# Two-layer attention and experts kernel: the last output projection rewritten (transposes from the output rows, bias on GpSimd, stores by quads)

## The chip, the core and the metric

One core of a Trainium2 chip runs the whole program. The metric is the device time in microseconds (us) from start to end of one execution; the result is the median of several executions, and one further execution is recorded by the hardware profiler.

## What is computed

The input x has 4 sequences of 1024 rows with 128 features, that is 4096 rows. Two layers follow one another. Each normalises x, runs an attention block and a mixture of experts (8 experts, the best two per row) on the normalised rows, and adds both to x. For this change only the end of the second layer's attention matters:

```python
att = softmax(masked scores)                      # 16 heads of 8 features, causal
y = att @ v
y = y.transpose(0, 2, 1, 3).reshape(B, T, C)      # 4096 rows of 128
y = y @ o_w.T + o_b                               # the output projection, with its bias
...
x = x + attention(xn) + experts(xn)
```

So the result is x plus the projected rows, plus the bias o_b in every row, plus the experts' rows. The four terms are added in float32, and sums may be taken in any order.

## The kernel before, in words

Rows are handled in 32 tiles of 128 rows (`NT = 32`), 8 tiles to a sequence (`TB = 8`). X (`[128, 32, 128]`) stays in SBUF during the whole program and is both the residual and the place where the result is summed. All work of an engine is one written-out order of instructions per engine, and semaphores tie the orders together.

The second attention runs 16 groups (`NG`): 4 sequences by 4 groups of 4 heads. A group has 10 slots (`NS`) of scores; each slot's scores are made by TensorE, exponentiated by ScalarE (lines 1464 and 1466) and multiplied into the values by TensorE (line 1355). At the end of a group ScalarE copies the summed values out of PSUM (`copy_oT`, line 1474), TensorE turns them into rows (`turn_out`, line 1366), and VectorE divides them by the softmax sums (`outputs`, lines 1584 and 1586) into `y_rows(b)`: a buffer of its own for sequence 0, and the place of the normalised rows XN for the other three. So when the last group ends, the output rows of the first three sequences and three quarters of the columns of the fourth are already there. One matter of order: PSUM banks 0 to 5 are handed out in pairs, in turn, to the scores and the small uses (`PLACE`, `banks_of`); `aux_free` counts the small uses that are done, and `N_AUX` is all of them, the last being the output rows of the last group. `exp1_done` counts the exponentials, `N_SCORES` in all.

Between groups 4 and 5 (`MOE_AT = 5`) stand the second layer's experts: 71 tiles of slots, matrix products by TensorE (lines 511, 522, 534, 536), with VectorE and ScalarE moving data between them. GpSimd sends the rows to their slots ahead of that by indirect DMAs (line 348), splits the latent rows of later groups (lines 1688 and 1690), and after the experts brings the experts' rows back, two tiles at a time, by indirect DMAs (line 363); VectorE adds them to X (`first_row`, line 1592, and `second_row`, line 1597) among the attention's later groups. The experts of the first layer are made in the same way, but there GpSimd also multiplies two halves of a hidden tile (line 333) for each of the 71 tiles.

The output projection comes last and handles quads of 4 tiles, 8 of them:

- ScalarE copies a quad of `y_rows` to a fixed buffer (`fix`, line 1508, `y_fixed`, two buffers), since TensorE runs the middle quads in a loop with register offsets.
- TensorE transposes the 4 tiles (`turn`, line 1423) into PSUM.
- ScalarE copies the transposed quad to SBUF (`copy_yT`, line 1514).
- TensorE multiplies it by the weights (`product`, line 1431).
- VectorE adds the bias from PSUM into a buffer (line 1712, `o_tmp`), and then that buffer into X (line 1715).
- The queue of SyncE stores a sequence (8 tiles, 512 KB) when its two quads are in X (line 1800).

All of it waits for `aux_free` at `N_AUX`, that is for the last group's output rows. The last group's own work on TensorE comes ahead of it in that engine's order:

```python
values(NG - 1, NS - 1)
turn_out(NG - 1)
project_out_pe(pe)
```

Of the kernel before, what the change touches and what calls it, by code (L numbers as in the profile page):

```python
# [29 lines left out]
P = 128  # L30
D = 128
# [51 lines left out]
def two_layers(nc, a, out):  # L83
    with ExitStack() as ctx:
# [102 lines left out]
        y_fixed, yT, o_tmp = [carve(2 * 4 * P).rearrange("p (k i c) -> p k i c", k=2, i=4) for _ in range(3)]  # L187
# [904 lines left out]
        def combine(dve, l, m, k, tiles):  # L1092
# [9 lines left out]
            for t in range(tiles):  # L1102
# [8 lines left out]
        (x_att1, aux_full, aux_free, lt_hi_done, score_done, exp1_done, pv1_done, oT_ready, max_ready, y_done, y_ready,  # L1111
         y_t, yT_ready, o_done, chain1, hm_ready, const1, passed_pe, lt_made, lt_copied, lt_split) = (
            S(n) for n in ("x_att1 aux_full aux_free lt_hi_done score_done exp1_done pv1_done oT_ready max_ready y_done "
                           "y_ready y_t yT_ready o_done chain1 hm_ready const1 passed_pe "
# [139 lines left out]
        def attention1_pe(pe):  # L1254
# [156 lines left out]
            turn_out(NG - 1)  # L1411
            project_out_pe(pe)

        def project_out_pe(pe):
            pe.wait_ge(exp1_done, N_SCORES)
            pe.wait_ge(aux_free, N_AUX)

            def turn(n, k):
                pe.wait_ge(y_ready, n + 1)
                if not known_below(n, 2):  # L1420
                    pe.wait_ge(yT_ready, n - 1)
                for i in range(4):
                    mm = pe.transpose(PS[:, k, i * P:(i + 1) * P], y_fixed[:, k, i, :], ident[:])
                mm.then_inc(y_t, 1)

            def product(n, k):
                pe.wait_ge(yT_ready, n + 1)
                if not known_below(n, 2):
                    pe.wait_ge(y_done, n - 1)
                for i in range(4):  # L1430
                    mm = pe.matmul(PS[:, 2 + k, i * P:(i + 1) * P], yT[:, k, i, :], ow[:], start=True, stop=True)
                mm.then_inc(o_done, 1)

            def step(n, k):
                if not known(n, NT // 4 - 1):
                    turn(n + 1, 1 - k)
                product(n, k)
            turn(0, 0)
            tile_loop(pe, 0, NT // 4, step, unroll=2)
# [62 lines left out]
        def project_out_act(act):  # L1502
            act.wait_ge(aux_free, N_AUX)

            def fix(n, k):
                if not known_below(n, 2):
                    act.wait_ge(y_t, n - 1)
                act.activation(y_fixed[:, k, :, :], y_rows(n // 2)[:, 4 * (n % 2):4 * (n % 2) + 4, :], ACT.Copy).then_inc(y_ready, 1)

            def copy_yT(n, k):  # L1510
                act.wait_ge(y_t, n + 1)
                if not known_below(n, 2):
                    act.wait_ge(o_done, n - 1)
                act.activation(yT[:, k, :, :].rearrange("p i c -> p (i c)"), PS[:, k, :], ACT.Copy).then_inc(yT_ready, 1)

            def step(n, k):
                if not (isinstance(n, int) and n >= NT // 4 - 2):
                    fix(n + 2, k)
                copy_yT(n, k)
            fix(0, 0)  # L1520
            fix(1, 1)
            for n in range(NT // 4):
                step(n, n % 2)
# [5 lines left out]
        def attention1_dve(dve):  # L1529
# [60 lines left out]
            def first_row(n, b):  # L1590
                dve.wait_ge(L[1]["gathered"][b], 32 * (n // 2 + 1))
# [91 lines left out]
        def attention1_pool(pool):  # L1683

            def split(q, half):
# [5 lines left out]
                                   ALU.subtract).then_inc(lt_split, 1)  # L1691
            scattered = 0
            for q in range(NG):
                for x in range(NS):
# [3 lines left out]
                    if (1, 7) <= (q, x) and scattered < NT:  # L1698
                        scatter_pool(pool, 1, scattered, scattered + 1)
                        scattered += 1  # L1700
                    if (q, x) in GATHERS:
# [3 lines left out]
        def project_out_dve(dve):  # L1705
            dve.wait_ge(L[1]["gat_used"], NT)

            def step(n, k):
                dve.wait_ge(o_done, n + 1)
                if not known_below(n, 2):  # L1710
                    dve.wait_ge(x_att1, n - 1)
                dve.tensor_tensor(o_tmp[:, k, :, :], PS[:, 2 + k, :].rearrange("p (i c) -> p i c", i=4),
# [205 lines left out]
```

## Time and profile before

| what | us |
|---|---|
| median of 3 runs | 1300.08 (1299.8 to 1300.88) |
| the profiled execution, its own time | 1299.15 |
| its span, first to last instruction | 1297.4 |
| TensorE busy in the span | 1147.4 |
| VectorE busy | 857.9 |
| ScalarE busy | 698.0 |
| GpSimd busy | 434.6 |

In the rows, PE is TensorE's matrix work, PEld its loading of the stationary operand, DVE VectorE, ACT ScalarE, POOL GpSimd and SP SyncE. "L1355" is line 1355 of the kernel. All starts are counted from the span's start. Busy times of different engines overlap, so they don't add up to the span; what sets the end is the chain of work that ended last.

### The profile page before, as it was taken

Reading aid. Unit: us, or ns where it says so; the run is one execution under the profiler, and the core shown is the slowest. Engines: PE = TensorE matmul, PEld = TensorE weight load, DVE = VectorE, ACT = ScalarE, POOL = GpSimd, SP = SyncE. Lnnn points to the kernel's source line nnn. Section 1 sums busy time; section 2 is a strip of 40 time slices with the busy share of each in tenths; the row PEclk is TensorE's granted clock in tenths of the full one; section 3 lists DMA queues with packets and bytes.
Section 4 is the critical chain, followed back from the end, with each engine's and each line's share of the span. In section 5 each row is a group of like instructions: output and inputs, shape, how many; then the busy total and the mean of one; then the engine's idle time right before and its main releaser. Section 6 shows DMA issues by size and latency. Waiting matters only on the chain.

```text
span 1297.4 us, 33343 instructions
## 1 busy us (share of the span) xinstructions
PE 1147.4 (88%) x11723; PEld 689.4 (53%) x11724; DVE 857.9 (66%) x1680; ACT 698.0 (54%) x1247; POOL 434.6 (33%) x401
## 2 busy tenths in 40 slices
PE   4767869999899475999998999999999999999997
PEld 4545647777576352444443677764444444444445
DVE  6855547877567587887775666666666666766733
ACT  3545446666544351555665455555555555555554
POOL 1057744444367410117675000002212334334320
PEclk9889979999899795999999999999999999999999
DMA  9613112111112200001311122210000000000002
GB/s 283 267 61 114 48 51 57 57 55 56 34 43 52 71 1 1 2 2 57 89 51 44 54 63 61 63 39 10 4 8 11 11 10 18 15 14 18 14 22 65
DMA packets 66259, 64.80 MB, mean 50 GB/s; under 512 B 11984, under 2 KB 57624, under 8 KB 66032
## 3 DMA queue, kind: packets, MB, share of 16 engines
q1 hardware_dynamic: 55632, 37.16, 9.7%
q0 software_dynamic: 10528, 26.23, 6.3%
q8 instruction: 73, 1.20, 0.4%
q14 instruction: 26, 0.21, 0.1%
HBM read 33.86 MB, written 29.23 MB: 49 GB/s over the span
## 4 chain that ended last, share of the span: by engine, by line
PE 67%; DVE 11%; issue 8%; POOL 7%; ACT 3%; DMA 2%; DVEq 1%; SPq 0%; ACTq 0%; POOLq 0%
PE PS L1333 19%; PE PS L1355 11%; PE PS L511 10%; POOL slots_in L348 6%; PE PS L1297 5%; PE PS L534 4%; PE PS L522 4%; DVE maxima L1546 4%; PE PS L536 2%; ACT arena L1464 2%; PE PS L1339 2%; PE PS L1304 1%; PE PS L499 1%; PE PS L1366 1%; PE PS L448 1%
## 5 line engine op out<-in xcount | busy, mean ns | idle before, releaser
L1546 DVE TENSOR_REDUCE maxima<-PS 128x2 f32<-128x1024 f32 (+1 forms) x256 | 294.8, 1158 | 154.1 <-PE PS L1304 98.0
L1464 ACT ACTIVATE arena<-PS 128x1024 f32<-128x1024 f32 x256 | 261.9, 1024 | 235.8 <-PE PS L1333 122.9
L1333 PE MATMUL PS<-arena 64*128 64x512 f16 (+3 forms) x2304 | 252.6, 325 | 14.4 <-ACT arena L1464 9.9
L1333 PEld LDWEIGHTS PS<-arena 64*128 64x128 f16 x2304 | 87.2, 94 | 158.5 <-issue 89.9
L511 PE MATMUL PS<-weights,xeT 128*128 x852 | 165.4, 331 | 4.0 <-ACT xeT L662 0.6
L1688 POOL CAST arena<-arena 128x1024 f16<-128x1024 f32 x29 | 30.7, 1057 | 410.4 <-ACT arena L1452 410.4
L348 POOL DMA_INDIRECT slots_in<-XN,slot x128 | 135.7, 1060 | 90.1 <-issue 47.1
L1355 PE MATMUL PS<-arena 128*32 128x512 f32 (+3 forms) x1536 | 157.0, 496 | 1.2 <-ACT arena L1464 0.9
L1297 PE MATMUL PS<-arena 64*128 64x512 f16 (+3 forms) x768 | 124.2, 334 | 12.4 <-DVE maxima L1546 6.0
L1333 PE MATMUL PS<-arena,shift_unit 64*128 64x512 f16 (+3 forms) x768 | 125.4, 323 | 0.0
L333 POOL TENSOR_TENSOR arena<-arena 128x408 f32<-128x408 f32 x71 | 74.6, 1051 | 96.8 <-DVE arena L1028 96.8
L511 PEld LDWEIGHTS PS<-weights,xeT 128*128 128x128 f16 x852 | 81.7, 98 | 44.7 <-issue 13.3
L534 PE MATMUL PS<-weights,arena 103*128 (+1 forms) x497 | 99.2, 275 | 7.1 <-DVE ye L1056 5.3
L363 POOL DMA_INDIRECT gat<-slots_out,slot x64 | 61.1, 954 | 120.0 <-DVE X L1597 107.7
L1028 DVE TENSOR_TENSOR arena<-PS,arena 128x816 f32<-128x816 f32 x71 | 71.5, 1007 | 44.5 <-PE PS L511 37.5
L1048 DVE TENSOR_TENSOR arena<-PS,arena 102x512 f16<-102x512 f32 (+1 forms) x142 | 88.2, 621 | 4.1 <-ACT arena L683 2.7
L536 PE MATMUL PS<-weights,arena 102*128 (+1 forms) x497 | 90.8, 220 | 0.0
L627 ACT ACTIVATE arena<-PS,nmax 128x1024 f32<-128x1024 f32 x32 | 35.6, 1114 | 91.2 <-DVE rden L977 67.8
L522 PE MATMUL PS<-ident,arena 128*102 128x128 f32 (+1 forms) x497 | 78.2, 274 | 0.2 <-DVE arena L1036 0.2
L683 ACT ACTIVATE arena<-PS 102x512 f16<-102x512 f32 (+1 forms) x142 | 76.0, 535 | 2.8 <-PE PS L522 2.4
L363 POOL DMA_INDIRECT arena<-slots_out,slot x64 | 61.1, 955 | 38.5 <-issue 17.7
L669 ACT ACTIVATE arena<-PS 128x352 f32<-128x352 f32 x71 | 33.0, 464 | 69.6 <-PE PS L511 69.6
(184 smaller groups left out, 1992.7 us busy)
## 6 DMA issues: line engine op xcount, KB each, us to landing
slots_in<-gat POOLq DMA_DIRECT2D x2, 4608.0 KB, 21.3
xe<-slots_in SPq DMA_DIRECT2D x142, 64.0 KB, 1.8
slots_out<-ye SPq DMA_DIRECT2D x142, 64.0 KB, 1.5
arena<-in_w_in SPq DMA_DIRECT2D x4, 816.0 KB
arena<-in_b_in SPq DMA_DIRECT2D x1, 3264.0 KB, 17.2
arena<-in_w SPq DMA_DIRECT2D x4, 704.0 KB, 4.1
X<-in_x SPq DMA_DIRECT2D x4, 512.0 KB, 6.5
slots_in<-XN,slot POOLq DMA_INDIRECT x128, 2.2
```

Of the source, the lines that this page charges most:

```text
L348: pool.indirect_dma_start(out=slots_in[l], out_offset=bass.IndirectOffsetOnAxis(ap=slot[l][c][:, n:n + 1], axis=0), in_=XH[:, n, :], in_of ...
L363: pool.indirect_dma_start(out=gathered_rows[l][:, 2 * (n % buffers) + c, :], out_offset=None, in_=slots_out[l], in_offset=bass.IndirectOff ...
L511: mm = pe.matmul(PS[:, 2 * k + c, 0:FW], xeT_parts[:, k, x, :], w_in_parts[l][w][:, bass.ds(e, 1), c * FW:(c + 1) * FW], start=((x, w) == ...
L522: mm = pe.transpose(PS[0:m, 5 + 2 * k, c * P:(c + 1) * P], hid[:, k, f:f + m], ident[:])
L534: pe.matmul(bank, hidT[0:with_bias, k, 0, c, :], w_dn_parts[l][0:with_bias, bass.ds(e, 1), c, :], start=(c == 0), stop=False)
L536: mm = pe.matmul(bank[:, D:2 * D], hidT[0:m, k, 1, c, :], w_dn_parts[l][0:m, bass.ds(e, 1), c, 0:D], start=False, stop=(c == len(chunks) - 1))
L1048: dve.tensor_tensor(hidT[0:rows, k, 1, :, :].rearrange("p a b -> p (a b)"), PS[0:rows, 5 + 2 * k, 0:cols], hidT[0:rows, k, 0, :, :].rearra ...
L1297: mm = pe.matmul(PS[:, first + half, at_col:at_col + width], lt_hi[rows, q % 2, i // 4, m, (i % 4) * P:(i % 4 + 1) * P], lat_hi[rows, b * ...
L1333: mm = pe.matmul(PS[:, first + half, at_col:at_col + width], left[rows, keys] if t < 3 else left[rows, :], right[rows, q % 2, c, m, querie ...
L1355: mm = pe.matmul(PS[32 * h:32 * h + 32, 6 + c, 512 - width:512], v_flat[:, v0:v0 + 32], prob1[:, x % 2, h, at_col:at_col + width], start=( ...
L1464: act.activation(prob1[:, x % 2, 2 * n:2 * n + 2, :], banks, ACT.Exp, scale=RANK ** -0.5).then_inc(exp1_done, 1)
L1546: dve.tensor_reduce(maxima1[:, q % 2, :, m, column], banks[:, :, 0:width], AX.X, ALU.max).then_inc(aux_free, 1)
```

## The change

- TensorE's part of the projection is written out for all 8 quads, so that `turn` reads `y_rows` directly; the buffer `y_fixed` and ScalarE's copies into it (line 1508) are gone.
- The turns of quads 0 and 1 stand ahead of the last group's `turn_out` in TensorE's order; after it, product n is followed by turn n + 2. Only from quad 6 on is the last group's output waited for. The banks are the two pairs that `turn_out` doesn't use.
- The bias is added to X by GpSimd, two tiles at a time, 16 instructions, after its last indirect DMA of the sending (in the slot before group 5) and after the first product of the second experts. `first_row` waits for it.
- VectorE adds the product from PSUM straight to X, one instruction a quad in place of two; `o_tmp` is gone.
- The result is stored by quads (256 KB), 8 stores in place of 4.

```diff
--- before.py
+++ after.py
@@ -184,7 +184,8 @@
         gat0 = carve(8 * D).rearrange("p (i d) -> p i d", d=D)
 
         at[0] = 0
-        y_fixed, yT, o_tmp = [carve(2 * 4 * P).rearrange("p (k i c) -> p k i c", k=2, i=4) for _ in range(3)]
+        yT = carve(2 * 4 * P).rearrange("p (k i c) -> p k i c", k=2, i=4)
+        at[0] = 2 * 4 * F1 + 256
         lt_full = carve(2 * 512).rearrange("p (m t) -> p m t", m=2)
         at[0] = 0
         staged.append([carve(4 * F1) for _ in range(2)])
...
@@ -1408,35 +1409,43 @@
                     for use in small_uses(q, x):
                         small(use)
             values(NG - 1, NS - 1)
-            turn_out(NG - 1)
-            project_out_pe(pe)
-
-        def project_out_pe(pe):
+            project_out_pe(pe, turn_out)
+
+        NQ = NT // 4
+        OUT_FIRST = 2 * (PLACE["output", NG - 1] % 3)
+
+        def out_bank(kind, k):
+
+            return PS[:, (OUT_FIRST + 2 + 2 * kind + k) % 6, :]
+
+        def project_out_pe(pe, turn_out):
             pe.wait_ge(exp1_done, N_SCORES)
-            pe.wait_ge(aux_free, N_AUX)
+            pe.wait_ge(aux_free, N_AUX - 1)
 
             def turn(n, k):
-                pe.wait_ge(y_ready, n + 1)
-                if not known_below(n, 2):
+                if n >= 2:
                     pe.wait_ge(yT_ready, n - 1)
+                if n == NQ - 2:
+                    pe.wait_ge(aux_free, N_AUX)
                 for i in range(4):
-                    mm = pe.transpose(PS[:, k, i * P:(i + 1) * P], y_fixed[:, k, i, :], ident[:])
+                    mm = pe.transpose(out_bank(0, k)[:, i * P:(i + 1) * P], y_rows(n // 2)[:, 4 * (n % 2) + i, :], ident[:])
                 mm.then_inc(y_t, 1)
 
             def product(n, k):
                 pe.wait_ge(yT_ready, n + 1)
-                if not known_below(n, 2):
-                    pe.wait_ge(y_done, n - 1)
+                if n >= 2:
+                    pe.wait_ge(x_att1, n - 1)
                 for i in range(4):
-                    mm = pe.matmul(PS[:, 2 + k, i * P:(i + 1) * P], yT[:, k, i, :], ow[:], start=True, stop=True)
+                    mm = pe.matmul(out_bank(1, k)[:, i * P:(i + 1) * P], yT[:, k, i, :], ow[:], start=True, stop=True)
                 mm.then_inc(o_done, 1)
 
-            def step(n, k):
-                if not known(n, NT // 4 - 1):
-                    turn(n + 1, 1 - k)
-                product(n, k)
             turn(0, 0)
-            tile_loop(pe, 0, NT // 4, step, unroll=2)
+            turn(1, 1)
+            turn_out(NG - 1)
+            for n in range(NQ):
+                product(n, n % 2)
+                if n + 2 < NQ:
+                    turn(n + 2, n % 2)
 
 
         def attention1_act(act):
@@ -1500,27 +1509,13 @@
             project_out_act(act)
 
         def project_out_act(act):
-            act.wait_ge(aux_free, N_AUX)
-
-            def fix(n, k):
-                if not known_below(n, 2):
-                    act.wait_ge(y_t, n - 1)
-                act.activation(y_fixed[:, k, :, :], y_rows(n // 2)[:, 4 * (n % 2):4 * (n % 2) + 4, :], ACT.Copy).then_inc(y_ready, 1)
-
-            def copy_yT(n, k):
+            act.wait_ge(exp1_done, N_SCORES)
+            for n in range(NQ):
+                k = n % 2
                 act.wait_ge(y_t, n + 1)
-                if not known_below(n, 2):
+                if n >= 2:
                     act.wait_ge(o_done, n - 1)
-                act.activation(yT[:, k, :, :].rearrange("p i c -> p (i c)"), PS[:, k, :], ACT.Copy).then_inc(yT_ready, 1)
-
-            def step(n, k):
-                if not (isinstance(n, int) and n >= NT // 4 - 2):
-                    fix(n + 2, k)
-                copy_yT(n, k)
-            fix(0, 0)
-            fix(1, 1)
-            for n in range(NT // 4):
-                step(n, n % 2)
+                act.activation(yT[:, k, :, :].rearrange("p i c -> p (i c)"), out_bank(0, k), ACT.Copy).then_inc(yT_ready, 1)
 
 
         LATENTS = [use for use in ORDER if use[0] == "latent"]
@@ -1588,6 +1583,7 @@
                     o4[:, :, :, 0:HD], rden1[:].unsqueeze(3).to_broadcast([P, TB, HG, HD]), ALU.mult).then_inc(aux_free, 1)
 
             def first_row(n, b):
+                dve.wait_ge(biased, n // 2 + 1)
                 dve.wait_ge(L[1]["gathered"][b], 32 * (n // 2 + 1))
                 dve.scalar_tensor_tensor(out=X[:, n:n + 1, :], in0=gat[:, 2 * b:2 * b + 1, :], scalar=w_top[1][0][:, n:n + 1],
                                          in1=X[:, n:n + 1, :], op0=ALU.mult, op1=ALU.add).then_inc(L[1]["half_sum"], 1)
@@ -1689,6 +1685,10 @@
                 pool.wait_ge(lt_split, 2 * n - 1)
                 pool.tensor_tensor(lt_lo[:, q % 2, half, :, :], lt_full, lt_hi[:, q % 2, half, :, :],
                                    ALU.subtract).then_inc(lt_split, 1)
+            def add_bias(n):
+                two = slice(2 * n, 2 * n + 2)
+                pool.tensor_tensor(X[:, two, :], X[:, two, :], ob[:].unsqueeze(1).to_broadcast([P, 2, D]),
+                                   ALU.add).then_inc(biased, 1)
             scattered = 0
             for q in range(NG):
                 for x in range(NS):
@@ -1698,23 +1698,24 @@
                     if (1, 7) <= (q, x) and scattered < NT:
                         scatter_pool(pool, 1, scattered, scattered + 1)
                         scattered += 1
+                    if (q, x) == (MOE_AT - 1, NS - 1):
+                        for n in range(scattered, NT):
+                            scatter_pool(pool, 1, n, n + 1)
+                        scattered = NT
+                        pool.wait_ge(L[1]["up_done"], 1)
+                        for n in range(NT // 2):
+                            add_bias(n)
                     if (q, x) in GATHERS:
                         n = GATHERS[q, x]
                         gather_pool(pool, 1, n, n + 2)
 
         def project_out_dve(dve):
             dve.wait_ge(L[1]["gat_used"], NT)
-
-            def step(n, k):
+            for n in range(NQ):
                 dve.wait_ge(o_done, n + 1)
-                if not known_below(n, 2):
-                    dve.wait_ge(x_att1, n - 1)
-                dve.tensor_tensor(o_tmp[:, k, :, :], PS[:, 2 + k, :].rearrange("p (i c) -> p i c", i=4),
-                                  ob[:].unsqueeze(1).to_broadcast([P, 4, D]), ALU.add).then_inc(y_done, 1)
-                dve.wait_ge(y_done, n + 1)
-                dve.tensor_tensor(X[:, bass.ds(4 * n, 4), :], X[:, bass.ds(4 * n, 4), :], o_tmp[:, k, :, :],
+                four = slice(4 * n, 4 * n + 4)
+                dve.tensor_tensor(X[:, four, :], X[:, four, :], out_bank(1, n % 2).rearrange("p (i c) -> p i c", i=4),
                                   ALU.add).then_inc(x_att1, 1)
-            tile_loop(dve, 0, NT // 4, step, unroll=2)
 
 
         def stage_sp(sp, l, r):
@@ -1795,11 +1796,11 @@
             stage_sp(sp, 1, 0)
             stage_sp(sp, 1, 1)
             attention1_sp(sp)
-            for b in range(BATCH):
-                sp.wait_ge(x_att1, TB // 4 * (b + 1))
-                sp.dma_start(out[b * SEQ:(b + 1) * SEQ, :].rearrange("(n p) d -> p n d", p=P),
-                             X[:, b * TB:(b + 1) * TB, :]).then_inc(S("stored"), 16)
-            sp.wait_ge(S("stored"), 16 * BATCH)
+            for n in range(NQ):
+                sp.wait_ge(x_att1, n + 1)
+                sp.dma_start(out[4 * n * P:4 * (n + 1) * P, :].rearrange("(n p) d -> p n d", p=P),
+                             X[:, 4 * n:4 * n + 4, :]).then_inc(S("stored"), 16)
+            sp.wait_ge(S("stored"), 16 * NQ)
 
         @block.gpsimd
         def _(pool):
```

## Rows read from the trace of the kernel before

**Rows 1.** Head of the profile's page.
```profile
span 1297.4 us, 33343 instructions
```

**Rows 2.** Chain that ended last, from 1274 us: start, length, what it was.
```profile
1273.88 0.26 PE PS L1355 x4
...
1274.16 0.61 ACT arena L1474
...
1274.90 1.08 PE PS L1366 x8
...
1276.01 0.37 DVE rden L1584
...
1277.63 1.01 PE PS L1423 x4
...
1281.61 0.44 PE PS L1423 x4
1282.04 0.89 PE PS L1431 x8
...
1284.61 0.70 DVE arena L1712
...
1293.01 0.69 DVE X L1715
```

**Rows 3.** Windows: stretch, length, busy by engine, granted clock (PEclk), DMA share, GB/s.
```profile
920.00:960.00 40.00, 38.23 (x499) 17.68 (x495) 26.73 (x36) 22.87 (x24) 10.16 (x8) 1.00 0.03 9
...
1276.00:1277.60 1.60, 0.00 (x0) 0.00 (x0) 0.78 (x2) 0.74 (x2) 0.00 (x0) 1.00 0.00 0
...
1279.80:1280.60 0.80, 0.77 (x3) 0.77 (x4) 0.00 (x0) 0.80 (x2) 0.00 (x0) 0.50 0.00 0
...
1284.20:1291.50 7.30, 6.94 (x59) 6.40 (x57) 5.98 (x10) 3.76 (x7) 0.00 (x0) 1.00 0.48 145
...
1291.50:1294.00 2.50, 0.00 (x0) 0.00 (x0) 2.13 (x4) 0.00 (x0) 0.00 (x0) 1.00 0.74 210
```

**Rows 4.** Groups by line, 1274.2 to 1297: busy, mean ns, idle before.
```profile
L1431 PEld LDWEIGHTS PS<-ow,arena 128*128 128x128 f32 x64 | 8.4, 205 | 1.6 <-ACT arena L1514 1.2 <-issue 0.4
L1712 DVE TENSOR_TENSOR arena<-PS,ob 128x512 f32<-128x512 f32 x8 | 5.5, 686 | 5.0 <-PE PS L1431 4.9
...
L1514 ACT ACTIVATE arena<-PS 128x512 f32<-128x512 f32 x8 | 4.7, 586 | 1.2 <-PE PS L1423 1.2
```

**Rows 5.** Timeline: start, length, engine, line, what.
```profile
984.25 1.23 DVE L1546 TENSOR_REDUCE maxima<-PS 128x2 f32<-128x1024 f32 x1 [0.70 <-PE PS L1304]
985.39 0.20 DVE L1575 COPY shiftT<-PS 32x128 f16<-32x128 f16 x1
...
1253.17 0.42 DVE L1586 TENSOR_TENSOR XN<-PS,rden 128x256 f32<-128x256 f32 x1
...
1283.05 0.68 DVE L1712 TENSOR_TENSOR arena<-PS,ob 128x512 f32<-128x512 f32 x1
```

**Rows 6.** DMA issues: count, KB each, median us from issue to landing.
```profile
slots_out<-ye SPq DMA_DIRECT2D x142, 64.0 KB, 1.5
...
out<-X SPq DMA_DIRECT2D x4, 512.0 KB, 3.2
```

**Rows 7.** Groups of GpSimd over the whole span: busy, mean ns, idle before.
```profile
L333 POOL TENSOR_TENSOR arena<-arena 128x408 f32<-128x408 f32 x71 | 74.6, 1051 | 96.8 <-DVE arena L1028 96.8
L1690 POOL TENSOR_TENSOR arena<-arena 128x1024 f16<-128x1024 f32 x29 | 61.7, 2128 | 2.4
```

**Rows 8.** Waits in the second experts, 720 to 880: total us, times, longest.
```profile
POOL arena L1688 <- ACT arena L1452: 164.9, 1, 164.9
```

**Rows 9.** One VectorE line in the first experts (240 to 340), then in the second (720 to 880).
```profile
L1048 DVE TENSOR_TENSOR arena<-PS,arena 102x512 f16<-102x512 f32 x43 | 29.7, 691 | 0.9
...
L1048 DVE TENSOR_TENSOR arena<-PS,arena 128x384 f16<-128x384 f32 x70 | 38.6, 552 | 0.5 <-ACT arena L683 0.5
```

**Rows 10.** Line 1592, the first half of adding the experts' rows: shortest, median, longest ns, first and last start.
```profile
L1592 DVE SCALAR_TENSOR_TENSOR X<-gat,w_top,X x32: 330/344/352, 915.0 to 1260.7; 128x128 f32<-128x128 f32 x32
```

More of the change, by code:

```diff
@@ L1105, in combine @@
                                          in1=X[:, one, :], op0=ALU.mult, op1=ALU.add).then_inc(s["gat_used"], 1)
-        (x_att1, aux_full, aux_free, lt_hi_done, score_done, exp1_done, pv1_done, oT_ready, max_ready, y_done, y_ready,
+        (x_att1, aux_full, aux_free, lt_hi_done, score_done, exp1_done, pv1_done, oT_ready, max_ready, biased,
          y_t, yT_ready, o_done, chain1, hm_ready, const1, passed_pe, lt_made, lt_copied, lt_split) = (
-            S(n) for n in ("x_att1 aux_full aux_free lt_hi_done score_done exp1_done pv1_done oT_ready max_ready y_done "
-                           "y_ready y_t yT_ready o_done chain1 hm_ready const1 passed_pe "
+            S(n) for n in ("x_att1 aux_full aux_free lt_hi_done score_done exp1_done pv1_done oT_ready max_ready biased "
+                           "y_t yT_ready o_done chain1 hm_ready const1 passed_pe "
                            "lt_made lt_copied lt_split").split())
```

## The prediction, made before the changed kernel ran

> **What bounds the kernel now.** I read the page's head first for the span, 1297.40 us [rows 1], and then the chain of waits from the place where the change sits. The last group's values end at 1274.14 (1273.88 + 0.26), and from there to the span's end, 23.26 us, the chain passes from engine to engine [rows 2]: ScalarE's copy, the turn of the last group, VectorE's division, and (after ScalarE's copy into the fixed buffer) only at 1277.63 the first transpose of the projection. Everything in this stretch is on the path, since nothing else is left to do.
>
> The windows say where else it could count: in the groups of attention behind the experts TensorE is busy for 38.23 of 40 us, VectorE for 26.73 [rows 3], so there work taken from or given to another engine counts little.
>
> Three things are to be seen in the tail. First, the projection waits for the last group's output, although seven of its eight quads don't need the end of it: TensorE has no work from 1276.00 to 1277.60. Second, the granted clock falls after that gap. It is 1.00 through the gap and 0.50 from 1279.80 to 1280.60 [rows 3], that is 1.2 instead of 2.4 GHz, and four transposes take 1.01 us where the next take 0.44 [rows 2]. Third, from 1284.6 on VectorE is the pace. Its two additions cost 0.69 and 0.69 us a quad [rows 2, 4], and from 1284.61, when it begins the third quad's, to 1293.70 it finishes six quads: 9.09 / 6 = 1.51 us each. TensorE needs 0.44 for a turn and 0.89 for a product [rows 2], so 1.33.
>
> **The change part by part.** The tail is worked out from 1274.14.
>
> *TensorE's work, now written without a gap.* Eight turns by 0.44 are 3.52; the last group's turn is 1.08; eight products by 0.89 are 7.12 [rows 2]. The sum is 11.72, and TensorE ends at 1285.86. What each piece waits for must be there in time:
> - Turns 0 and 1 read sequence 0 and wait for the last but one output, written at 1253.17 + 0.42 [rows 5], and for exponentials already used. They take 0.88 us from 1274.14 on, while ScalarE's copy for the last turn runs until 1274.77 [rows 2]. So the last turn starts at 1275.02, not 1274.90; the 0.12 is within the sum.
> - ScalarE then copies quads 0 and 1, 0.59 us each [rows 4], to 1275.95; product 0 starts at 1276.10.
> - From there product n, turn n + 2 alternate: a turned quad has the 0.89 us of the product between to be copied in 0.59. This leaves 0.30 for two semaphore hops; the hop from TensorE to VectorE takes about 0.12 (products end at 1282.93, VectorE starts at 1283.05 [rows 2, 5]), so 0.06 is over. It is tight, and I come back to it.
> - VectorE's division for the last group (1276.01 to about 1276.83 in the old order) ends long before turn 6, at about 1282, wants it.
>
> *Issue.* Of TensorE's weight loads in the projection 0.4 us in all waited for nothing but issue [rows 4]. I add that 0.4 once: 1286.26.
>
> *VectorE.* One addition from PSUM in place of two; the new form (PSUM and X in, X out, 128x512) is that of line 1712 with another operand, 0.69 [rows 4]. Seven of the eight hide under TensorE's 1.33. The last is on the path: 1286.26 + 0.12 + 0.69 = 1287.07. With the bias half gone VectorE needs 0.69 a quad, and is no pace any more. ScalarE loses eight copies and needs 0.59.
>
> *Stores.* From VectorE's last end (1293.01 + 0.69 = 1293.70) to the span's end is 3.70 us now, with a last store of 512 KB that lands in 3.2 [rows 1, 2, 6]. The last store becomes 256 KB. Between the store of 64 KB at 1.5 us and this one [rows 6], a straight line gives 3.2 - 1.7 x 256/448 = 2.23, so 0.97 less: 2.73 after VectorE, 1289.80. The ends are 1.5 and 3.2 (-0.73, +0.97); I take the middle because both rows are stores of 512-byte rows by the same queue. That queue has nothing else left; eight issues replace four. Stores of 256 KB every 1.33 us are 197 GB/s; the DMA engines showed 210 GB/s at 0.74 of their time [rows 3], so one store has landed before the next needs the engines. The Trainium skill, "DMA: Bandwidth & Descriptors", section "Anatomy of one DMA", gives a constant 2.0 us and bytes / 436e3, for GpSimd's queue. It gives the 3.2 of the large store, but 2.15 for the small one, where the trace has 1.5; an estimate by it is 2.6 for a quad, and the whole would be 0.4 us longer.
>
> *The bias on GpSimd.* Sixteen additions of 128x256. Nearest rows: 128x408 in 1.05 us, 128x1024 in 2.13 [rows 7]; by their slope 0.79 each (0.66 in proportion to the smaller), 12.6 us in all. They stand after the last sending, in the second experts, where GpSimd now waits 164.9 us for its next work [rows 8]. Queued behind the new wait are only that latent split and the bringing back of rows, both after the experts. The first reader of a biased row runs at 915.0 [rows 10], some 190 us later. So it costs nothing on GpSimd. If that cover were gone, the first gathers would be 12.6 us later, in groups that TensorE paces [rows 3].
>
> *32 more waits* in VectorE's line 1592, all satisfied long before. A line that has two waits, 1575, starts at 985.39 before its predecessor ends (984.25 + 1.23) [rows 5]; I take 0. If each cost 0.1, it would be 3 us of VectorE spread over the 346 us of line 1592 [rows 10], in which it is not the pace [rows 3].
>
> **Sum.** 1297.40 - 1289.80 = 7.6 us less. The profiled execution took 1299.15 with 1.75 outside the span, and the median is 1300.08, 0.93 above it; I subtract from the median: **1292.5**.
>
> **The rivals.**
> 1. *The clock falls again.* Now it fell after TensorE had been idle for 0.76 and 1.65 us with one short turn between [rows 2, 3]; both gaps are filled. For: it did fall in this place, and with the same work. Against: from 1284.20 to 1291.50 TensorE ran the same mixture at 1.00, with gaps [rows 3]. Price: if it fell for as long as it can have now, from 1277.63 to 1281.61 [rows 2], half of those 4.0 us are lost: 1294.5.
> 2. *ScalarE's handshake is the pace.* If the 0.06 us of spare isn't there and each of six quads stands in turn, copy, product one after another: 0.44 + 0.12 + 0.59 + 0.12 + 0.89 = 2.16 in place of 1.33, six times 0.83 is 5.0: 1297.5. Against: two quads are in flight, and the product of the earlier one covers the copy; what is missing is then a tenth or two a quad. That smaller form, 0.2 x 6 = 1.2, gives 1293.7.
> 3. *GpSimd's additions hold up VectorE in the experts* (slower). Place: the first 12.6 us of the second experts. Price: if VectorE stood still whenever GpSimd adds, TensorE, which waits for VectorE in every tile, would lose up to 12.6 us that nothing gives back: 1292.5 + 12.6 = 1305.1. It decides from 7.6 of the 12.6 on. Against: in the first experts GpSimd works beside VectorE on every tile, and line 1048 takes 691 ns for 512 columns there, 1.35 ns a column, against 552 for 384, 1.44, in the second, where GpSimd is silent [rows 9]. No stretching is to be seen. The Trainium skill, "SBUF — State Buffer", section "SBUF: two separate sides", has a rule that speaks for this rival: the two engines share a port pair as an exclusive lock that is held for a whole instruction. It names VectorE's instructions with two SBUF inputs or in a two-port mode, and those of the experts read PSUM; by that rule, as by the row, nothing is lost.
> 4. *It doesn't do what it says*: the path to the end stays as long because the last group's output holds back more than quads 6 and 7. TensorE's order would have to stop at the last turn; it stops there for 0.12 at most. It would give 1300.
>
> **How the numbers follow.** A measurement of this kernel can tell about 0.2%, 2.6 us, from no change. Chances: the forecast with its own bounds, rival 2's smaller form among them, 0.80; rival 1, 0.09; rival 2 in full, 0.04 (half of it faster by over 2.6, as half a handshake is likelier than a whole one); rival 3 in full, 0.03, and 0.01 for anything else slower; rival 4, 0.03. Faster by over 0.2%: 0.80 + 0.09 + 0.02 = 0.91; within: 0.02 + 0.03 = 0.05; slower: 0.04. The range goes down to the forecast with the store at 1.5 (-0.73), no issue stalls (-0.4) and the last turn at its loads' pace (0.88 as for two turns, -0.2): 1291.2. It goes up to rival 1 with the store at 3.2: 1294.5 + 0.97 = 1295.5.
>
> **What would show it.** In the changed profile: no line 1508; turns of quads 0 and 1 between the last values and the last group's turn; granted clock 1.00 until TensorE's end; TensorE ending about 12 us after the last values; VectorE's last addition within 0.9 us of that; the last quad's store landing in about 2.2 us. In the second experts: sixteen additions of GpSimd of about 0.8 us, lines 1048 and 1056 unchanged in mean, and the experts no longer. The prediction is wrong if the granted clock is 0.5 in the tail, if loads of TensorE wait for ScalarE's copy on every quad, or if the start of group 5 moves.

## The result and the profile after

The changed kernel took 1289.51 us in the median of four executions (1288.52 to 1291.01), the kernel before beside it 1299.94 (1298.48 to 1300.88): 10.4 us less, ratio 0.993 with a 95% interval from 0.9908 to 0.9952. The forecast was 1292.5, in a range from 1291.2 to 1295.5. The direction was right, and the time lies under the range.

The pair of profiles says something else than the medians. The span went from 1297.4 to 1289.2, 8.2 us less. The head of the changed kernel's page:

```profile
span 1289.2 us, 33345 instructions
```

The chain that ended last, from the last group's values on (start, length, what; answers to [rows 2]):

```profile
1272.29 1.68 PE PS L1356 x24
1273.97 1.02 PE PS L1431 x8
1275.00 0.87 PE PS L1367 x8
1275.87 0.89 PE PS L1439 x8
1276.76 0.44 PE PS L1431 x4
1277.20 0.89 PE PS L1439 x8
1278.09 0.44 PE PS L1431 x4
1278.53 0.89 PE PS L1439 x8
...
1283.41 0.44 PE PS L1431 x4
1283.85 1.86 PE PS L1439 x16
1285.71 0.02 issue
1285.73 0.69 DVE X L1717
```

The values end at 1273.97, against 1274.14 before: up to there the two profiled executions are equal within 0.2 us. From there the whole chain is TensorE: the turns of quads 0 and 1 (line 1431), the last group's turn (1367), then products (1439) and turns without a gap, to 1285.71. VectorE's one addition and the store follow. The tail is 15.23 us long where it was 23.26.

Windows over this stretch (columns as in [rows 3]):

```profile
1273.97:1276.00 2.03, 2.03 (x20) 2.03 (x20) 0.09 (x1) 1.68 (x3) 0.00 (x0) 1.00 0.04 8
1276.00:1280.00 4.00, 4.00 (x38) 4.00 (x38) 2.61 (x5) 1.30 (x3) 0.00 (x0) 1.00 0.28 81
1280.00:1285.70 5.70, 5.70 (x51) 5.50 (x50) 2.90 (x5) 2.29 (x4) 0.00 (x0) 1.00 0.70 204
```

TensorE is busy in all of it, and the granted clock (third from the end) is 1.00 throughout; the 0.50 of before is gone. Groups by line in the tail, with idle time ahead (answers to [rows 4]):

```profile
L1439 PEld LDWEIGHTS PS<-ow,arena 128*128 128x128 f32 x64 | 7.8, 192 | 0.0
L1717 DVE TENSOR_TENSOR X<-X,PS 128x512 f32<-128x512 f32 x8 | 5.5, 688 | 4.2 <-PE PS L1439 4.0
L1518 ACT ACTIVATE arena<-PS 128x512 f32<-128x512 f32 x8 | 4.7, 597 | 5.2 <-PE PS L1431 5.2
```

VectorE and ScalarE now wait for TensorE; TensorE's loads wait for nobody. ScalarE's copy of quad 2, from the timeline (start, length):

```profile
1277.24 0.60 ACT L1518 ACTIVATE arena<-PS 128x512 f32<-128x512 f32 x1 [1.49 <-PE PS L1431]
```

The turn of quad 2 ends at 1277.20, the copy at 1277.84, and product 2 starts only at 1278.53, since product 1 and the turn of quad 3 both stand between: 0.69 us are over. The stores and GpSimd's additions (DMA issues, as [rows 6]; line 1690, shortest, median, longest ns):

```profile
out<-X SPq DMA_DIRECT2D x8, 256.0 KB, 2.3
```

```profile
L1690 POOL TENSOR_TENSOR X<-X,ob x16: 712/718/722, 714.9 to 725.1; 128x256 f32<-128x256 f32 x16
```

And VectorE's line in the second experts that [rows 9] show, first over the 12 us and more beside GpSimd's additions (713 to 728), then over 720 to 880:

```profile
L1049 DVE TENSOR_TENSOR arena<-PS,arena 128x384 f16<-128x384 f32 x5 | 2.8, 551 | 0.0
...
L1049 DVE TENSOR_TENSOR arena<-PS,arena 128x384 f16<-128x384 f32 x70 | 38.6, 552 | 0.5 <-ACT arena L684 0.5
```

551 and 552 ns, as before the change: the additions stretch nothing there.

So the question for the experiments was not the tail but the 2.2 us between 10.4 (medians) and 8.2 (spans).

### The profile page after: what moved, and what is told of

It is laid out like the page before. It is cut to its first block, busy times and chain, and to the rows that moved or that the text cites. A ratio compares the mean times of both kernels' runs of the same rounds, so it can differ in the third digit from the quotient of the medians.

```text
span 1289.2 us, 33345 instructions
## 1 busy us (share of the span) xinstructions
PE 1145.1 (89%) x11723; PEld 688.8 (53%) x11724; DVE 853.0 (66%) x1672; ACT 693.3 (54%) x1239; POOL 446.5 (35%) x417
## 4 chain that ended last, share of the span: by engine, by line
PE 68%; DVE 11%; POOL 8%; issue 7%; ACT 3%; DMA 2%; DVEq 1%; SPq 0%; ACTq 0%; POOLq 0%
PE PS L1334 19%; PE PS L1356 11%; PE PS L512 10%; POOL slots_in L349 6%; PE PS L1298 5%; PE PS L535 4%; PE PS L523 4%; DVE maxima L1541 4%; PE PS L537 2%; ACT arena L1473 2%; PE PS L1340 2%; PE PS L1305 1%; PE PS L500 1%; PE PS L1367 1%; POOL arena L364 1%
## 5 line engine op out<-in xcount | busy, mean ns | idle before, releaser
L1037 DVE TENSOR_TENSOR arena<-arena,PS 128x352 f32<-128x352 f32 x71 | 37.0, 522 | 50.5 <-ACT arena L670 50.5
## 6 DMA issues: line engine op xcount, KB each, us to landing
slots_in<-gat POOLq DMA_DIRECT2D x2, 4608.0 KB, 20.9
```

## The experiments

In the diffs, `...` stands for code that is left out, within a line too.

**The same kernel again.** No edit.

> The changed kernel once more, in five rounds beside the kernel before. Theory A (the whole gain is the tail: the pair of profiles gave 8.2 us from span to span, with both kernels equal within 0.2 us up to the last values; the larger difference of the medians, 10.4 us, is scatter of the executions): ratio about 0.9937, 8 us less, spans of single executions scattered over 2 us for either kernel. Theory B (2 us more come from a place outside the tail that the pair of profiles happened not to show): ratio about 0.992, 10.4 us less, again.

Measured: 1289.46 (1285.96 to 1293.15), ratio 0.9937, interval 0.9913 to 0.9961. The kernel before, beside it, had fifteen executions from 1289.73 to 1300.99, median 1297.27. So its three runs that stood ahead of the prediction, 1299.8 to 1300.88, lay close together by chance, and above the middle. The tail in this profile is 15.24 us (1272.16 to 1287.4). Theory A's number came out, but the interval holds theory B's 0.992 too: the scatter is much larger than the 2 us that I had supposed, and its place was not yet known.

**The bias left out.**

```diff
-                dve.wait_ge(biased, n // 2 + 1)
...
-                        pool.wait_ge(L[1]["up_done"], 1)
-                        for n in range(NT // 2):
-                            add_bias(n)
```

> The changed kernel without GpSimd's sixteen additions and without the wait for them (the bias is left out of the result). Theory A: nothing changes, within 0.3 us of the changed kernel in span, the second experts as long as before; means of VectorE's lines 1048 and 1056 there equal. The rival by which GpSimd's additions hold up VectorE: this one is shorter in the second experts by a part of 12.6 us. Theory B in the form that the moved bias gives the 2 us: this kernel keeps them.

Measured: 1290.04 (1283.74 to 1293.03), span 1289.0. From the last sending to the first bringing back, the stretch with the second experts in it, it takes 192.3 us (706.8 to 899.1), with the additions 192.0 (707.9 to 899.9), and 192.4 before the change. Within these 0.4 us GpSimd's sixteen additions cost nothing and give nothing. Theory B in the form of the bias is out. The span is no shorter than the changed kernel's because one of its stores, the last, landed in 3.1 us instead of 2.3.

**Stores by sequence again.**

```diff
-            for n in range(NQ):
-                sp.wait_ge(x_att1, n + 1)
...
+            for b in range(BATCH):
+                sp.wait_ge(x_att1, TB // 4 * (b + 1))
```

> The changed kernel with the four stores of 512 KB in place of eight of 256 KB. By the straight line between the rows of 64 and 512 KB: 0.97 us longer at the end, 3.7 us from VectorE's last addition to the span's end in place of 2.78. By a constant of 2.0 us and bytes / 436e3: 0.6 us longer. If the last store's size doesn't matter: 0.

Its DMA issues, as [rows 6]:

```profile
out<-X SPq DMA_DIRECT2D x4, 512.0 KB, 3.2
```

VectorE ends at 1284.85 and the span at 1288.5: 3.65 us, against 2.78 for quads. That is 0.87 more, between the 0.97 of the straight line and the 0.6 of the constant, nearer the line. The other profiles agree: 3.6 to 3.7 us behind VectorE with stores of 512 KB, 2.7 to 2.8 with 256 KB, but for the 3.5 of the kernel without the bias. In the median of seven executions (1290.28, from 1283.6 to 1293.15) so small a difference can't be seen.

**The turns behind the last group again.**

```diff
-            pe.wait_ge(aux_free, N_AUX - 1)
+            pe.wait_ge(aux_free, N_AUX)
...
             turn(0, 0)
             turn(1, 1)
-            turn_out(NG - 1)
```

with `turn_out(NG - 1)` ahead of the projection.

> The changed kernel with the turns of quads 0 and 1 behind the last group's turn, and all of the projection waiting for the last group's output, as before the change. If the order alone gives back TensorE's gap: product 0 starts at about 1278.2 instead of 1275.9, the end is 2.4 us later than in the changed kernel. If the granted clock falls in that gap as it did before the change: 2 us more, 4.4 in all, with the clock at 0.5 for 3 to 4 us after it.

The windows of its tail, whose values end at 1264.79:

```profile
1266.64:1267.60 0.96, 0.00 (x0) 0.01 (x1) 0.78 (x2) 0.00 (x0) 0.00 (x0) 1.00 0.00 0
...
1268.60:1269.60 1.00, 1.00 (x5) 0.71 (x4) 0.00 (x0) 0.80 (x2) 0.00 (x0) 0.50 0.00 0
1269.60:1270.60 1.00, 1.00 (x7) 1.00 (x7) 0.00 (x0) 0.24 (x1) 0.00 (x0) 0.50 0.00 0
...
1273.10:1280.00 6.90, 6.90 (x64) 6.90 (x63) 3.69 (x6) 2.98 (x5) 0.00 (x0) 1.00 0.66 197
```

TensorE is idle for 0.96 us while VectorE divides, and then the granted clock is 0.50 until about 1271.4, as before the change. The tail is 19.0 us, 3.8 more than with the turns ahead (4.4 had been expected); the median of nine executions is 1292.98, 3.5 above the changed kernel's beside it. In its chain the first two turns take 1.59 us, the first product 1.97 and the next turn 0.62, where the changed kernel has 1.02, 0.89 and 0.44: 1.8 for the clock. The other 2.0 are the gaps: TensorE is idle for 0.77 and 0.98 us, and the last group's turn takes 1.08 instead of 0.87. The order alone brings the gaps and the fall back. It is so in every profile of this case: in the five with the two gaps the granted clock is 0.50 for a stretch that begins between 0.5 us ahead of the projection's first turn and 0.4 us behind the start of its first product, and in the nine without them it is 1.00 until TensorE's end. Filling the gaps is nearly half of the gain.

This profile held the clue for the scatter too. Its span is 1283.8, though its tail is the longest of the four. It is early from the first layer on: its first experts begin at 164.50, those of the others at 170.7 to 171.4.

**What makes the executions scatter.** GpSimd sends the first layer's rows by 64 indirect DMAs (line 348) while VectorE makes eight subtractions for the experts' weights (line 320) with two SBUF inputs. Two of the sendings in the kernel before, with a subtraction, from the timeline of all engines:

```profile
95.25 0.97 POOL L348 DMA_INDIRECT slots_in<-XN,slot  x1 [0.30 <-issue]
...
96.47 1.86 DVE L320 TENSOR_TENSOR weights<-arena,weights 128x1632 f16<-128x1632 f32 x1 [3.33 <-ACT weights L315]
96.53 2.65 POOL L348 DMA_INDIRECT slots_in<-XN,slot  x1 [0.30 <-issue]
```

The sending that starts just behind a subtraction takes 2.65 us where its neighbour takes 0.97; it ends 0.85 after VectorE does (98.33 and 99.18). How often this happens hangs on how the two series fall together. To take the subtractions away, ScalarE writes zeros where VectorE had subtracted, so this kernel leaves the low halves of the first experts' weights out:

```diff
+            if l == 0:
+                lo = round_of_weights(l, r)[2]
+                act.activation(hi, whole, ACT.Copy)
+                act.activation(lo, whole, ACT.Copy, scale=0.0).then_inc(weights_hi[l], 1)
+                return
...
+            if l == 0:
+                dve.sem_inc(weights_split[l], 1)
+                return
```

> The changed kernel, but the low halves of the first experts' weights are zero, written by ScalarE, so that VectorE makes none of its eight subtractions with two SBUF inputs while GpSimd sends the rows of the first layer (those low halves are left out of the result). Theory A says that the scatter of the executions (1289.7 to 1301.0 for the kernel before, 1286.0 to 1293.2 for the changed one) arises there: GpSimd's sending instruction takes 0.97 us alone and up to 2.65 beside such a subtraction, depending on how the two fall together. Then all 64 take 0.97 here, the first experts start at about 164.5 as in the one profile that was 6.5 us early, the time is some 6 us under the changed kernel's, 14 under that of before (ratio about 0.989), and single executions lie within 3 us. Rival: the scatter comes from the loads at the start or from the granted clock; then it stays at 7 us and more.

Measured: 1281.19, four executions between 1280.34 and 1282.53, beside seven of the kernel before between 1296.92 and 1300.67; ratio 0.9866, interval 0.9849 to 0.9882. The sending as a group, here, then in the changed kernel (70 to 172):

```profile
L357 POOL DMA_INDIRECT slots_in<-XN,slot x64 | 63.0, 984 | 66.2 <-DVE slot L949 42.9 <-issue 23.3
```

```profile
L349 POOL DMA_INDIRECT slots_in<-XN,slot x64 | 70.5, 1102 | 66.9 <-DVE slot L941 42.9 <-issue 24.0
```

A mean of 984 ns instead of 1102, 7.5 us less in sum, and the first experts begin at 162.75 instead of 170.84. GpSimd's wait for VectorE is the same 42.9, so it isn't a VectorE with less to do that made this earlier; and from the first experts' start to the second's it takes 538.9 us, against 541.1 and 538.6 in two profiles of the changed kernel, so the zeros didn't shorten the experts. The time fell as theory A said, even further: 8 us under the changed kernel, where 6 were expected. The scatter fell too: the executions here have a standard deviation of 1.0, the changed kernel's ten have 2.1 and all 37 of the kernel before 2.5.

How much of the scatter this was is less clear than theory A has it. In the profile that was 6.6 us ahead of the kernel before at the first experts, the sendings themselves are only 3.3 us shorter together (66.4 against 69.7); the other 3.3 are shorter waits ahead of them and between them (64.7 against 68.0), of which 2.3 waited for nothing that the profile shows. In the other nine profiles with the subtractions the first experts begin between 170.46 and 171.47, while from there to the second experts it takes from 538.6 to 541.1. That part lies behind the sending, and its cause stays open.

**The change measured where little scatters.** The same edit on the kernel before, and on the changed one again, on one chip.

> The kernel before, without VectorE's subtractions beside the first sending, as in splits_off (low halves of the first experts' weights zero), so that executions scatter little. Beside after_splits_off on the same chip it measures the change alone. Theory A (all of the gain is what the pair of profiles showed): 8.2 us above after_splits_off. Theory C (the granted clock stays at 0.5 for some 3.5 us in some executions of the tail of before and for some 7 in others, as two profiles of kernels with that tail showed; the pair of profiles had a short one): 8.2 to 10 us above, about 9 in the middle, with two levels some 1.7 us apart among the executions. Theory B (a place outside the tail): 10.4.

> The changed kernel without those subtractions, once more, for the comparison on one chip: 1281.2 again, executions within 3 us, granted clock 1.00 through the tail in its profile.

Measured: 1290.77 (1288.71 to 1291.21, six executions; ratio to the kernel before 0.9938, interval 0.992 to 0.9955) and 1282.11 (1280.83 to 1284.43, five; 0.988, interval 0.986 to 0.99). The difference of the medians is 8.7 us, that of the means 7.9, uncertain by some 1.7 either way from the scatter of the six and five. That leaves B's 10.4 out, and does not tell A's 8.2 from C's 9. Two levels are there among the executions with the old tail (1288.7 and 1288.8, the others from 1290.7 up), but that they come from the tail's clock is not shown: the profile, of the upper level, has a tail of 23.64 us, 0.4 over [rows 2], and lost about 1.5 us behind the second experts, where the granted clock was 0.85 between 855 and 860 and 0.80 between 860 and 865, and 1.00 in the changed kernel's.

**VectorE's second addition alone, put back.** GpSimd's additions and the wait for them go.

```diff
-                dve.tensor_tensor(X[:, four, :], X[:, four, :], out_bank(1, n % 2)..., ALU.add).then_inc(x_att1, 1)
+                dve.tensor_tensor(o_tmp[:, n % 2, :, :], out_bank(1, n % 2)..., ob..., ALU.add).then_inc(y_done, 1)
+                dve.wait_ge(y_done, n + 1)
+                dve.tensor_tensor(X[:, four, :], X[:, four, :], o_tmp[:, n % 2, :, :], ALU.add).then_inc(x_att1, 1)
```

> The changed kernel with the bias added by VectorE in the tail again, two instructions a quad, and none by GpSimd. If VectorE was the pace before the change, it is again: 1.46 to 1.51 us a quad from product 0 on, last addition ending about 2.1 us later after the last values than in the changed kernel (14.6 instead of 12.45). If not: 0.7 us, for the second addition of the last quad alone.

One execution, 1290.23. VectorE's timeline (start, length), quads 2 and 3 of 0 to 7:

```profile
1277.49 0.69 DVE L1714 TENSOR_TENSOR arena<-PS,ob 128x512 f32<-128x512 f32 x1
1278.21 0.69 DVE L1717 TENSOR_TENSOR X<-X,arena 128x512 f32<-128x512 f32 x1
1278.82 0.69 DVE L1714 TENSOR_TENSOR arena<-PS,ob 128x512 f32<-128x512 f32 x1
1279.54 0.69 DVE L1717 TENSOR_TENSOR X<-X,arena 128x512 f32<-128x512 f32 x1
```

VectorE is the pace again, but at 1.36 us a quad, not 1.46 to 1.51: its last addition ends 13.83 us after the values (1271.86 to 1285.69), 1.4 later than in the changed kernel and not 2.1; 0.7 of it is the last quad's second addition itself. Written out, the pair of additions follows at once; in the loop of before, register work and issue stood between them. I had counted the loop's overhead as the additions': the pair needs hardly more than TensorE's 1.33.

**The one addition alone, on the kernel before.** The bias by GpSimd as in the change, and in VectorE's loop one addition from PSUM:

```diff
-                dve.tensor_tensor(o_tmp[:, k, :, :], PS[:, 2 + k, :]..., ob..., ALU.add).then_inc(y_done, 1)
-                dve.wait_ge(y_done, n + 1)
-                dve.tensor_tensor(X[:, bass.ds(4 * n, 4), :], X[:, bass.ds(4 * n, 4), :], o_tmp[:, k, :, :],
+                dve.tensor_tensor(X[:, bass.ds(4 * n, 4), :], X[:, bass.ds(4 * n, 4), :], PS[:, 2 + k, :]...,
                                   ALU.add).then_inc(x_att1, 1)
```

> The kernel before with one part of the change alone: the bias by GpSimd in the second experts, VectorE's single addition from PSUM. Fixed copies, order, loops and stores are those of before. TensorE's 1.33 us a quad is then the pace: from the last values to the span's end 20.9 us, 2.4 less than the 23.26 of before. Rival: the fall of the clock and the wait for the last group's output hide it, and less than 1 us is gained. The clock falls as before in either case.

Its chain, whose values end at 1271.86:

```profile
1275.35 1.10 PE PS L1423 x4
...
1277.64 2.08 PE PS L1431 x8
1279.72 0.85 PE PS L1423 x4
1280.57 1.71 PE PS L1431 x8
1282.28 0.44 PE PS L1423 x4
...
1290.21 0.69 DVE X L1720
```

One execution, 1296.35: 22.6 us to the span's end (1294.5), only 0.6 less than before. The rival's number came out, and the picture says how. VectorE waits for TensorE on every quad, but TensorE's clock stayed low until about 1282.3, for 6.8 us (turn 0.85, product 1.71 against 0.44 and 0.89), where it had been 3.4 us in the kernel before. What VectorE gave, the clock took, but not because VectorE was faster: the kernel of the next experiment has VectorE's two additions, and its clock was as long at 0.50 (6.8 us). The first two turns and products of the chain take 5.74 us (1.10, 2.08, 0.85, 1.71) where the chain of [rows 2] has 4.11 (1.01, 1.77, 0.44, 0.89). Without these 1.6 the tail would be 21.0, where 20.9 had been expected. So whether the addition alone gives 0.6 us or 2.3 hangs on how long the fall lasts, and one execution doesn't say which is usual.

**GpSimd beside VectorE.** The kernel before, with

```diff
+            pool.wait_ge(y_done, 1)
+            for i in range(10):
+                pool.tensor_tensor(lt_full[:, 0, :], lt_full[:, 1, :], lt_full[:, 1, :], ALU.add).then_inc(S("beside"), 1)
+                pool.wait_ge(S("beside"), i + 1)
```

> The kernel before, and beside its projection GpSimd makes ten additions of 128x512 with two SBUF inputs in a buffer that nobody reads any more. VectorE's line 1712 has one SBUF and one PSUM input, line 1715 two SBUF inputs. If the shared port is locked by an instruction with two SBUF inputs against one of GpSimd: 1715 goes from 692 ns to up to 692 plus one GpSimd addition (about 1.2 us), 1712 stays at 686. If it is locked against any VectorE instruction that reads SBUF: both get longer. If not at all: neither. In this kernel VectorE is the pace, so the span gets longer by what is lost.

One execution, 1299.3. Timeline of VectorE, quads 1 to 3 (lines 1716 and 1719 are 1712 and 1715 of the kernel before):

```profile
1282.18 0.69 DVE L1716 TENSOR_TENSOR arena<-PS,ob 128x512 f32<-128x512 f32 x1 [0.86 <-PE PS L1431]
1282.91 0.98 DVE L1719 TENSOR_TENSOR X<-X,arena 128x512 f32<-128x512 f32 x1
1283.82 0.68 DVE L1716 TENSOR_TENSOR arena<-PS,ob 128x512 f32<-128x512 f32 x1
1285.05 1.41 DVE L1719 TENSOR_TENSOR X<-X,arena 128x512 f32 x1 [0.55 <-DVE arena L1716]
1286.38 0.68 DVE L1716 TENSOR_TENSOR arena<-PS,ob 128x512 f32<-128x512 f32 x1
```

Line 1719, with two SBUF inputs, goes up to 0.98 and 1.41 us here and to 0.81 in the last two quads. Each of these four ends 0.53 or 0.54 us after the GpSimd addition that it met; the others stay at 0.69, and they began ahead of GpSimd's first or at most 0.14 us before one of its additions ended. Line 1716, with one input from PSUM, stays at 0.68 to 0.69. GpSimd pays as well: the eight of its additions that begin while line 1719 runs take 1.37 to 1.55 us, the two others 1.05, and the ten 14.08 together. What this cost the tail can't be read off: with 25.55 us it is 2.3 longer than [rows 2], but the chain ends with GpSimd's additions, and the clock was low for 3.4 us longer.

**The last quad in halves**, an attempt at a shorter end: the last product, addition and store in two parts, the second part in another bank.

```diff
...
+                    bank = out_bank(0, 0) if n == NQ - 1 and i >= 2 else out_bank(1, k)
...
+                first, tiles = (4 * n, 4) if n < NQ - 1 else (NT - 4 + 2 * (n - NQ + 1), 2)
...
```

> The changed kernel with the last quad in halves, nothing left out: 0.8 us less from the last values to the span's end than the 15.24 of the changed kernel, in its profile. In the medians this is under the scatter of the executions.

The same on the base with the even sending:

> after_splits_off with the last quad's addition and store in two halves, the second half of its product in another bank. VectorE's last addition 0.41 instead of 0.69, the last store of 128 KB landing in 1.8 instead of 2.3 by the line through 1.5 (64 KB), 2.3 (256 KB) and 3.2 (512 KB): 0.8 us less than after_splits_off. Rival: the fixed part of a store and an addition hides it, 0.3 us or less.

The DMA issues of last_halves:

```profile
out<-X SPq DMA_DIRECT2D x7, 256.0 KB, 2.3
out<-X SPq DMA_DIRECT2D x2, 128.0 KB, 2.3
```

A miss. The tail is 15.16 us (1271.94 to 1287.1) against 15.24, and 15.09 against 15.19 on the other base. VectorE ends 0.27 earlier, but a store of 128 KB lands no sooner than one of 256, and the time behind VectorE grows from 2.79 to 2.98. In the medians (1288.73, ratio 0.9922 with the interval 0.9899 to 0.9945; and 1281.12, ratio 0.9872, interval 0.9851 to 0.9893) the difference is within the scatter. This version is no better than the changed kernel.

## Why the prediction was right or wrong

*Right, and shown:* TensorE is the pace of the new tail and never waits for ScalarE (rival 2 out). But the handshake was not tight: I had given a copy only the 0.89 of one product, while the turn of the next quad stands in that place too, and 0.69 us were over, not 0.06. Only the last quad has a product alone there, and about 0.25 over. The clock stays at 1.00 with the gaps filled (rival 1 out), and falls again when they are put back. GpSimd's additions run in the second experts, where they cost nothing (rival 3 out); they took 0.72 us each, not 0.79. The end moved (rival 4 out). VectorE was the pace before and is none now; of its 1.51 us a quad the additions made 1.36, and the loop around them the rest.

*Terms that were mis-sized*, each against the changed kernel's chain: TensorE 11.74 us, not 11.72 + 0.4: the issue waits that I added don't occur in the written-out order. That 11.74 is so near to 11.72 is luck: the last turn took 0.87 as part of a stream, not 1.08, while the first two turns took 1.02 and not 0.88 and the last two products 1.86 and not 1.78. From TensorE's end to VectorE's end 0.71, not 0.81. Behind VectorE 2.78, not 2.73. The tail came out at 15.23 where the sum gave 15.66, so the spans differ by 8.2, not 7.6. This is a fifth of the miss.

*What failed* is the last step of the sum, "the median is 1300.08, 0.93 above it; I subtract from the median: 1292.5", and the range built on it. It took three runs within 1.1 us for the kernel's time. Of the 3.0 us between forecast and result, 0.9 are the 0.93 by which that median lies over the profiled execution, 1.5 the distance of the changed kernel's profiled execution (1291.01) from its own median, and 0.5 the terms just named. In all, the kernel before had 37 executions from 1289.73 to 1301.06, median 1298.1; the changed one had ten from 1285.96 to 1293.15, median 1289.5. The 10.4 us of the first comparison hold about 2 us of that scatter; over all executions the difference is 8.6, and where the first sending was made even it is 8.7. Most of the scatter arises ahead of the tail: in the ten profiles with VectorE's subtractions the last values end between 1264.8 and 1274.1. A part comes from GpSimd's sending beside these subtractions in the first layer: without them the standard deviation fell from 2.5 and 2.1 us to between 1.0 and 1.8 in the four runs. Another part lies between the first experts and the second, and stays open. In the range, I had put the bounds of every price but none for the base. With 1298.1 for it the same working gives 1290.5, in a range from 1289.2 to 1293.5 that holds the result; but that I know only afterwards.

Also missed: the price of the clock in the tail of before is not fixed. Of the five profiles that have the gaps, three had it low for 3.4 us and two for 6.8. An average gain somewhat over 8.2 is what this would give; 8.6 and 8.7 agree with it, but their scatter is too large to show it. That part stays open, and so does what moved the clock behind the second experts in one profile.

The parts of the 8.0 us of the tail, each measured by putting it back: the order 3.8 (with the clock's fall in it), VectorE's second addition 1.4, the stores 0.9. That leaves about 2, which I put down to the fixed copies and the loops; they were not put back alone, so this is not shown. Nor need the parts add up in another order: the one addition on the kernel before gave 0.6, with the clock low for twice as long.

## What to carry to other kernels

A serial tail is worth reading as one chain: each piece on it that can start without the last input should stand ahead of it, and the work that fills a gap may also keep the clock. Price a part with the others in place: VectorE's second addition was worth 1.4 us there, and 0.6 alone, in an execution whose clock was low for longer. And before a change of half a per cent is forecast, ask how far executions of the same kernel lie apart and which stage makes them so; three close runs don't tell.

## What the runs showed of the hardware that I had not expected

- GpSimd's preparing of an indirect DMA takes 0.97 us, and 2.65 when it starts just behind a VectorE subtraction of 1.86 us with two SBUF inputs, ending 0.85 after it; without these subtractions the kernel was 8 us faster. In the tail, VectorE's addition with two SBUF inputs took up to 1.41 us beside GpSimd's instead of 0.69, and the one with a PSUM input didn't change; GpSimd's own took 1.37 to 1.55 beside one of the former and 1.05 otherwise. The Trainium skill, "SBUF — State Buffer", section "SBUF: two separate sides", calls the pair of ports that both engines use an exclusive lock, taken by whichever comes first and held for the whole instruction; both observations agree with it. It was a rule for this kernel after all, in a place where I had not looked.
- Stores of rows of 512 bytes landed in 2.3 us for 128 KB and for 256 KB, and in 3.2 for 512 KB. My straight line from 1.5 us (64 KB, to another tensor) gave 2.23 for the quad and would give 1.74 for 128 KB; below the quad it was wrong. The constant of 2.0 us and bytes / 436e3 of the Trainium skill, "DMA: Bandwidth & Descriptors", section "Anatomy of one DMA", which it states for GpSimd's queue, gives 2.3, 2.6 and 3.2 as estimates for these stores of SyncE's: the ends agree, the middle is 0.3 over.
- With TensorE's gaps in the tail the granted clock was 0.50 for 3.4 us in three profiles (the kernel before among them) and for 6.8 in two, with the same work of TensorE ahead of it.
